# Broadcast loads of delta and C in a Mamba kernel, each issued as four loads of 32 rows

### What is the reference?

```python
# one layer: x + LN(bidirectional Mamba(LN(x))), then x + LN(gated feed-forward(LN(x)))
def _mamba(x, in_w, conv_w, conv_b, xproj_w, dt_w, dt_b, Alog, Dp, out_w):
    xz = x @ in_w.T
    xi, z = jnp.split(xz, 2, axis=-1)
    xc = lax.conv_general_dilated(jnp.swapaxes(xi, 1, 2), conv_w, (1,), [(D_CONV - 1, 0)], feature_group_count=D_INNER)
    u = jnp.swapaxes(jax.nn.silu(xc + conv_b[None, :, None]), 1, 2)
    x_dbl = u @ xproj_w.T
    dt = x_dbl[..., :DT_RANK]
    Bm = x_dbl[..., DT_RANK:DT_RANK + D_STATE]
    Cm = x_dbl[..., DT_RANK + D_STATE:]
    delta = jax.nn.softplus(dt @ dt_w.T + dt_b)
    A = -jnp.exp(Alog)
    dA = jnp.exp(jnp.einsum('bld,dn->bldn', delta, A))
    dBu = jnp.einsum('bld,bln,bld->bldn', delta, Bm, u)
    # h = dA * h + dBu along l; y = sum over n of h * C
    ...
    y = jnp.moveaxis(ys, 0, 1) + u * Dp
    return y * jax.nn.silu(z) @ out_w.T

def _block(x, ...):
    out_fw = _mamba(x, ...) + x
    xb = jnp.flip(x, axis=1)
    out_bw = jnp.flip(_mamba(xb, ...) + xb, axis=1)
    out = jnp.concatenate([out_fw, out_bw], axis=-1) @ proj_w.T + proj_b
    return layernorm(out) * ln_w + ln_b

h = jax.nn.silu(_tlin(x, w1_w, w1_s)) * _tlin(x, w2_w, w2_s)
h = jax.nn.gelu(_tlin(h, h1_w, h1_s), approximate=False)
h = jax.nn.gelu(_tlin(h, h2_w, h2_s), approximate=False)
return _tlin(h, w3_w, w3_s)
```

### What was edited?

Each load of 512 KB, whose access pattern had the four groups outermost, the 32 rows inside them and the row of 4 KB innermost, becomes four loads of 128 KB, one for each group, with the 32 rows outermost. The waits on the loads count four completions instead of one. The order of stores, loads and compute is unchanged.

```diff
--- before.py
+++ after.py
@@ -342,7 +342,7 @@
             elif u < NR:
                 eng.wait_ge(rep_first[u - NEAR], 16 * NJ)
             else:
-                eng.wait_ge(rep_in[s][q], 16)
+                eng.wait_ge(rep_in[s][q], 16 * NJ)
 
         def counts(engine, step):
             return TAKEN[engine, stream(step)]
@@ -361,8 +361,9 @@
             def c_load(s, d):
 
                 sp.wait_ge(c_out[s][d], 16)
-                rows = c_dram[s, d].rearrange("(a j) m l -> j a (m l)", a=1).to_broadcast([NJ, DW, NK * L])
-                sp.dma_start(CR[:, s, d, :, :].rearrange("p m l -> p (m l)"), rows).then_inc(c_in[s][d], 16)
+                for j in range(NJ):
+                    rows = c_dram[s, d, j:j + 1].rearrange("a m l -> a (m l)").to_broadcast([DW, NK * L])
+                    sp.dma_start(CR[DW * j:DW * (j + 1), s, d, :, :].rearrange("p m l -> p (m l)"), rows).then_inc(c_in[s][d], 16)
 
             def delta_store(s, q):
 
@@ -381,8 +382,8 @@
             def rep_load(s, q):
 
                 sp.wait_ge(delta_out[s][q], 16)
-                rows = delta_dram[s, q].rearrange("(a c) r l -> a c (r l)", a=1).to_broadcast([NJ, DW, NR * L])
-                sp.dma_start(REP[:, s, q, :, :].rearrange("p r l -> p (r l)"), rows).then_inc(rep_in[s][q], 16)
+                for j in range(NJ):
+                    sp.dma_start(REP[DW * j:DW * (j + 1), s, q, :, :], delta_dram[s, q]).then_inc(rep_in[s][q], 16)
 
             load(XT[:, 0, :, :], x_seq[0], x_in[0])
             load(n_in[:, 0, :], w["in_t"][:, 0, 0:DI], w_in[0])
@@ -505,7 +506,7 @@
 
                 s, q, d, r, l, n = unit(u)
                 if u == first_of(s, d):
-                    pool.wait_ge(c_in[s][d], 16)
+                    pool.wait_ge(c_in[s][d], 16 * NJ)
                 pool.wait_ge(scan_done, u + 1)
                 if goes_on(u):
 
@@ -839,7 +840,7 @@
             def product(u):
 
                 s, q, d, r, l, n = unit(u)
-                dve.wait_ge(c_in[s][d], 16)
+                dve.wait_ge(c_in[s][d], 16 * NJ)
                 dve.wait_ge(scan_done, u + 1)
                 nc.vector.tensor_tensor(state(u), state(u), CR[:, s, d, :, l:l + n], ALU.mult).then_inc(prod_ready, 1)
```

### Where does the old version spend its time?

The page is one execution under the profiler, slowest core; times in us unless marked ns, Lnnn a source line. Parts: engine busy times, 40 slices in busy tenths (PEclk is TensorE's granted clock), DMA queues, the critical chain, the costliest instruction groups (busy, mean ns, idle before and its releaser), DMA issues.

```text
span 198.1 us, 7754 instructions; the slowest of 8 cores (191.8 to 198.1 us)
## 1 busy us (share of the span) xinstructions
PE 150.8 (76%) x3390; PEld 117.6 (59%) x3390; DVE 134.1 (68%) x217; ACT 115.9 (59%) x264; POOL 97.3 (49%) x83
## 2 busy tenths in 40 slices
PE   7769349867788598810089972939999999999991
PEld 7547237646466376400056752727658888999991
DVE  2897953999898395800198899997899794461005
ACT  2127417989697089300499999509999530483150
POOL 6013820749998648830084665947595542210002
PEclk9999966999999789985559997585999999999998
DMA  3740862222215222222210000000000000000001
GB/s 66 156 123 22 323 199 100 103 103 109 89 45 158 102 102 108 110 105 106 105 41 3 3 3 0 3 3 0 7 2 3 5 3 0 0 3 26 0 0 30
DMA packets 7257, 12.25 MB, mean 62 GB/s; under 512 B 1384, under 2 KB 4784, under 8 KB 7224
## 3 DMA queue, kind: packets, MB, share of 16 engines
q1 hardware_dynamic: 7224, 11.76, 17.5%
HBM read 10.25 MB, written 1.25 MB: 58 GB/s over the span
## 4 chain that ended last, share of the span: by engine, by line
PE 46%; DVE 18%; issue 15%; DMA 14%; SPq 4%; ACT 1%; DVEq 0%; ACTq 0%
PE bank L1033 11%; PE dbu L897 8%; DMA delta_rows<-delta 7%; DVE prod L837 6%; DMA c_rows<-x_dbl 5%; PE y L916 5%; PE bank L1026 4%; DVE u L738 3%; DVE normed L686 3%; PE dbu L1033 3%; PE bank L1047 3%; PE bank L875 2%; SPq L385 2%; PE y L910 2%; DMA delta_rep<-delta_rows 2%
## 5 line engine op out<-in xcount | busy, mean ns | idle before, releaser
L514 POOL TENSOR_TENSOR prod<-prod,c_rep 128x1024 f32<-128x1024 f32 (+1 forms) x39 | 75.5, 1949 | 33.3 <-DVE prod L837 17.9
L837 DVE TENSOR_TENSOR_SCAN prod<-decays,dbu 128x1024 f32<-128x1024 f32 (+1 forms) x32 | 63.2, 2007 | 30.1 <-ACT decays L630 15.6
L897 PE MATMUL dbu<-b_on_diagonals,du_t 64*32 64x128 f32 x2048 | 43.5, 301 | 24.9 <-DVE prod L837 22.6
L630 ACT ACTIVATE decays<-delta_rep,a_rep 128x255 f32<-128x255 f32 (+2 forms) x152 | 56.4, 454 | 9.9 <-issue 9.7
L897 PEld LDWEIGHTS dbu<-b_on_diagonals,du_t 64*32 64x32 f32 x2048 | 32.4, 116 | 37.0 <-DVE prod L837 27.4
L538 ACT ACT_TABLE_LOAD x22 | 28.2, 1283 | 1.1 <-PEq L1095 0.7
L444 POOL TENSOR_TENSOR rstd<-var_eps,minus_half 128x1 f32<-128x1 f32 (+1 forms) x14 | 8.5, 608 | 35.4 <-DVE var_eps L679 35.3
L916 PE MATMUL y<-prod,fold 128*32 128x256 f32 (+1 forms) x320 | 17.4, 357 | 0.0
L993 PE MATMUL bank<-ident,du 128*32 128x128 f32 x256 | 10.5, 302 | 8.0 <-issue 7.5
L993 PEld LDWEIGHTS bank<-ident,du 128*32 128x32 f32 x256 | 7.8, 120 | 10.6 <-issue 9.6
L916 PEld LDWEIGHTS y<-prod,fold 128*32 128x32 f32 x320 | 11.0, 119 | 4.7 <-issue 0.9
(11 more groups left out here) (110 smaller groups left out, 205.9 us busy)
## 6 DMA issues: line engine op xcount, KB each, us to landing
delta_rep<-delta_rows SPq DMA_DIRECT2D x7, 512.0 KB
h_t<-in_h_t_dram SPq DMA_DIRECT2D x4, 512.0 KB, 14.2
c_rep<-c_rows SPq DMA_DIRECT2D x4, 512.0 KB
delta_rows<-delta SPq DMA_DIRECT2D x7, 128.0 KB
w_t<-in_w_t_dram SPq DMA_DIRECT2D x3, 256.0 KB, 10.8
x_tok<-in_x_dram SPq DMA_DIRECT2D x2, 128.0 KB, 3.1
in_t<-in_in_t_dram SPq DMA_DIRECT2D x2, 128.0 KB, 3.9
z_t<-in_in_t_dram SPq DMA_DIRECT2D x1, 256.0 KB, 5.4
```

The source lines that it names most:

```text
L514: nc.gpsimd.tensor_tensor(state(u), state(u), CR[:, s, d, :, l:l + n], ALU.mult).then_inc(pool_prod_ready, 1)
L630: i_ = act_fn(DA[:, u % NDA, pitch * k + 1:pitch * k + 1 + hi - lo], delta_, ACT.Exp, scale=AR[:, NR * q + r, k:k + 1])
L837: nc.vector.tensor_tensor_scan(h_, a_, b_, 0.0, ALU.mult, ALU.add).then_inc(scan_done, 1)
L897: i_ = mm(o, DUT[rows, q, g, DW * r:DW * (r + 1)], DG[rows, d, g, j:NS // 2:NJ, :], start=True, stop=True)
```

### How long did it take before?

| | before |
|---|---|
| median of 3 runs | 199.45 us (197.87 to 200.56) |
| the profiled execution's own time | 199.92 us |
| its span on the slowest core | 198.1 us |
| spans of the 8 cores | 191.8 to 198.1 us |
| mean granted TensorE clock of the cores | 0.893 to 0.913 |
| busy: PE / DVE / ACT / POOL | 150.8 / 134.1 / 115.9 / 97.3 us |
| DMA packets, bytes | 7257, 12.25 MB, mean 62 GB/s |
| loads of 512 KB into delta_rep and into c_rep | 7 and 4 |

### Faster or slower?

The kernel now needs 8.2% less time.

| | before | after |
|---|---|---|
| median | 199.39 us (197.87 to 200.56, 4 runs) | 184.37 us (182.27 to 185.95, 4 runs) |
| ratio after / before | | 0.918, 95% interval 0.906 to 0.930 |
| the profiled execution, its span on the slowest core | 199.92 us, 198.1 us | 182.27 us, 180.5 us |
| mean granted TensorE clock of the cores | 0.893 to 0.913 | 0.927 to 0.959 |
| busy: PE / DVE / ACT / POOL | 150.8 / 134.1 / 115.9 / 97.3 us | 147.8 / 133.7 / 116.1 / 97.2 us |

A forecast was written before the change was run, and what follows sets the result against it. The prediction took the DMA queue, with four of 16 engines working, to bound the stage. It summed 199.5 - 19 (14.8 us gap plus some 4 us of ScalarE's wait) + 2 = 182.5 us, range 178 to 189 us.

The forecast's parts named there:

- four engines worked on an old load: Delta loads from 30 to 99 us: 100 to 110 GB/s at 0.2 of 16 DMA engines, read as four engines working.
- The gap: VectorE's scan wait behind the first decays of sequence 1: 14.8 us, expected to go whole as delta lands earlier.
- The rate: Delta loads on all 16 engines: 323 GB/s, 512 KB from about 5 to 1.6 us, last four from 20 to 6.5.
- The 4 us of ScalarE's 6.9 us wait: ScalarE's other wait, read as delta loads in transit: of its 6.9 us some 4 us were to reach VectorE.
- The 2 us given back for catching up: 2 us added back to the forecast time for engines that used the gap to catch up.
- The issues: SyncE: 33 more issues of about 0.54 us, 18 us in all; the last four loads' sixteen 8.6 us; stalls shrink.
- The sum: Whole kernel: 14.8 us and some 4 us saved, 19 us, less 2 us given back: 182.5 us.
- The rival on record: Rereading the same rows keeps 105 GB/s; extra issues delay the last loads about 3 us: 202 us; no separate chance given.

### Why was the prediction right, and where it missed?

**The main cause, shown.** The gain comes from the number of DMA engines that share a load, which follows the outermost count of its pattern. With four loads of 128 KB as in the changed kernel but 4 outermost in all of them, the kernel took 199.67 us, 0.998 (0.994 to 1.002) of the kernel before, and the queue ran at 105 GB/s on a quarter of the engines; with 32 outermost it took 184.37 us, 0.918 (0.906 to 0.930). So cutting the loads into four, with all of them on four engines, gave nothing, and the last four delta loads need no cutting: as single loads of 512 KB with 128 rows outermost they kept the kernel at 185.43 us, 0.927 (0.919 to 0.934). In one pair of runs the cutting was worth a little: with the delta loads on sixteen engines and the C loads on four, the kernel took 0.938 of the time before where each C load was cut into four, and 0.959 where it was whole. Why is open. That four engines worked on an old load the prediction had read from the low share of busy engines, and that was right. The Trainium skill (DMA: Bandwidth & Descriptors, Why a DMA increments its semaphore by 16 and not by 1) has a load use the largest number of engines up to 16 that divides the slowest dimension of both of its patterns. The small packets of this case agree: 4 for each load with 4 outermost, 8 with 8, 16 with 32 or 128.

**The gap: right.** The prediction took VectorE's 14.8 us before the first scan of sequence 1 as time spent on delta loads in transit, and had it vanish whole. Over eight cores its mean went from 14.7 us to nothing. The last delta load is issued at 66.9 us, the queue's packets end at about 71 us, and ScalarE starts those decays at 77.7 us, so there are some 6 us to spare. That is why the mis-sized rate below cost nothing in this step.

**The rate: mis-sized.** It was put at 323 GB/s, 1.6 us for 512 KB and 6.5 us for the last four blocks of delta. That figure was the mean of a slice of 4.95 us that is in part idle. From 23 to 24 us, with all engines busy, the kernel before moved 410 GB/s at a DMA share of 1.01, 25 GB/s for each engine; weight loads over 128 partitions and small copies of delta ran there side by side. The new loads reached 224 GB/s on the slowest core while they kept all engines busy, 2.3 us for 512 KB: 14.4 GB/s for each engine instead of 26. From first to last packet the four blocks took 11.6 us at 181 GB/s, as a mean over eight cores, where the kernel before took about 20.8 us. With the last four blocks loaded as one load each, over 128 partitions, the mean was 247 GB/s and the best stretch of 2 us 305. The Trainium skill (SBUF - State Buffer, Door 1: the DMA port swizzle) has 32 neighbouring partitions reach 8 of the 16 ports of the memory. The direction of the two rates agrees with that; but that load differs from the others in its size and its source rows too, and no run here shows the ports themselves.

**The 4 us of ScalarE's 6.9 us wait: this step failed.** The prediction had 4 us of ScalarE's second wait, in the decays of sequence 0, reach VectorE. ScalarE's wait did vanish, but VectorE's stretch from the first to the 16th scan shrank only from 52.1 to 51.4 us, 0.7 us and not 4. TensorE took over as the limit. Within that stretch, as means over eight cores in us:

| kernel | stretch | VectorE waits for the decays | VectorE waits for TensorE | TensorE idle for no named cause |
|---|---|---|---|---|
| before | 52.1 | 4.6 | 4.8 | 4.9 |
| after | 51.4 | 0.8 | 7.0 | 7.1 |
| C loads alone changed | 49.0 | 0.4 | 5.7 | 5.6 |
| delta loads alone changed | 55.3 | 1.3 | 10.9 | 10.6 |

The wait for the decays fell by 3.8 us, as forecast; the wait for TensorE rose by 2.3 us, and 1.1 us without a named cause came on top. One core shows how. The kernel after, TensorE's timeline (start us, us, instruction, idle before it):

```profile
57.19 0.59 PE L911 MATMUL y<-u,d_diag 128*32 128x256 f32 x2
59.99 0.65 PE L911 MATMUL y<-u,d_diag 128*32 128x256 f32 x3 [2.21 <-issue]
...
60.44 3.59 PE L917 MATMUL y<-prod,fold 128*32 128x256 f32 x31
```

and VectorE's:

```profile
55.68 4.46 DVE L838 TENSOR_TENSOR_SCAN prod<-decays,dbu 128x1024 f32<-128x1024 f32 x2 [0.71 <-ACT decays L631]
64.15 0.42 DVE L771 TENSOR_TENSOR silu_z<-y,silu_z 128x256 f32<-128x256 f32 x1 [4.01 <-PE y L917]
```

TensorE stops for 2.2 us for nothing that the profile names, and behind that pause the granted clock is 0.51 from 60 to 62 us (a level near 1.2 GHz, against 2.4 before), so that the 31 matmuls behind it take 3.59 us where the kernel before needed 2.10 us at a granted clock of 1.00. VectorE waits 4.0 us there. The prediction let VectorE take what ScalarE gave, without asking what TensorE could deliver. The time was there to be had: with the C loads alone changed the stretch shrank to 49.0 us. With all loads changed it was 51.4 us, and 55.3 us when the delta loads alone were changed. So it is lost again together with the split delta loads, in TensorE's pauses. The last section has what they end with; that the loads cause them is likely and not shown.

**The 2 us given back for catching up: not needed.** The prediction gave back 2 us for engines that had used the gap to get ahead. From the 17th scan to the end the kernels took 99.1 and 98.4 us, so nothing that an engine had done ahead in the gap was missed afterwards. The 2 us had no row behind them.

**The issues: right.** The prediction counted 33 more issues of SyncE at 0.54 us each as harmless. Four issues took 1.7 to 2.3 us, and the last sixteen 8.15 us against a forecast of 8.6 us; they began at 58.8 us instead of 73.9, as the stalls ahead of them were gone.

**The sum, with some luck.** Of 19 us gross and 17 net, 15.0 us came by the medians and 17.3 us in the cores' mean spans of the two profiled executions. There the gap gave 14.8 us, the stretch before it 0.7, the earlier start of the first scan 1.2, which the prediction did not have, and the stretch behind the gap 0.7. The 3.3 us that were missing before the gap were made up by these last two and by the 2 us that were not given back; the number came out nearer than the steps. The rival on record, that repeated reads of the same rows hold the rate at 105 GB/s and the kernel takes 202 us, fell: the changed kernel reads the same rows as often, at 224 GB/s.

### What carries over to other kernels?

Look at the DMA share beside the rate: a queue that is never empty and stands at a quarter of the engines may have loads with few engines, and its cure here was a larger outermost count, not smaller loads. A broadcast whose copies stand outermost is the typical case; put the rows outermost, in one load for each copy. One load that spans all 128 partitions moved more, 247 against 181 GB/s over the four blocks, but it needed a copy of all four groups in DRAM and made this kernel no faster (185.43 us), since the loads had time to spare. In a queue kept in order, a slow load is charged to everything behind it, so a part of such a change can be worth more than its bytes: 3.8% for the 4 blocks of C, against 4.1% for the 7 of delta. And ask which engine becomes the limit once a wait is gone: here it was TensorE, and 3.3 of 4 us did not arrive.

### What did the runs show of the hardware that was not expected?

TensorE's pauses without a named cause depend on how the loads are set up. The longest before the matmuls of y that take u and d_diag was, as a mean over eight cores, 1.1 us before, 0.9 us with all loads on four engines, 2.2 us in the changed kernel, 2.5 us with the C loads alone changed, and 3.5 us with the delta loads alone. They fall in the same place of the program. Two rows show it, first of the kernel after:

```profile
PEld y L911 <- issue: 4.9, 9, 2.7
```

then with all loads on four engines:

```profile
PEld y L912 <- issue: 3.3, 9, 1.2
```

The traces show what such a pause ends with. The page lists a DMA queue of kind "instruction" with 27 packets of 16 KB. All 216 of TensorE's pauses of over 1 us without a named cause, in all eight kernels and on all cores, end 1.1 to 1.8 us after one of these packets has ended. That leaves little else than that TensorE was waiting for its instructions. There were 15 such pauses before, 18 with all loads on four engines, 19 with the C loads alone changed, 29 in the changed kernel and 40 with the delta loads alone. The page counts these packets to the same 16 DMA engines that the loads keep busy. That they come late because they stand behind the loads would fit, but no run took it alone.

A pattern of 4 x 8 rows over a contiguous source went out as 32 rows: 16 engines worked on it by the count of small packets. Only a step of zero, or a gap between the blocks, kept the 4. Whoever wants to set the number of engines should count the small packets.
